# Second attention of a transformer layer pair: 4 KB runs in the probability transfers, query and key parts placed by DMA, side work and maximum moved

**Profile.** How to read it: one execution, slowest core, us unless ns; L and a number is a source line. 1 busy time by engine, 2 the same in 40 slices (tenths; PEclk the granted TensorE clock), 3 DMA queues, 4 the chain that set the end, 5 groups by cost and what they waited for, 6 DMA issues and landing times. The chain is left out here.

```text
span 1625.3 us, 20086 instructions
## 1 busy us (share of the span) xinstructions
PE 1350.3 (83%) x6408; PEld 794.8 (49%) x6408; DVE 1301.4 (80%) x2123; ACT 807.5 (50%) x1324; POOL 142.3 (9%) x157
## 2 busy tenths in 40 slices
PE   6999999875688878787878787878878549999998
PEld 3444444444344434443444344444434237888886
DVE  6788888536887887888878888887887477999998
ACT  2166566633544444554445445554444225666665
POOL 3311222111000000000000000000000001111110
PEclk9899999867798999998989899998989768999999
DMA  5600010001767777877777777777677607666663
GB/s 186 205 28 27 27 53 2 2 1 26 176 158 176 165 165 179 182 168 169 179 162 177 172 181 171 172 181 176 156 161 166 149 15 167 155 154 154 154 154 78
DMA packets 311465, 216.53 MB, mean 133 GB/s; under 512 B 22080, under 2 KB 294080, under 8 KB 307200
## 3 DMA queue, kind: packets, MB, share of 16 engines
q1 hardware_dynamic: 311216, 215.18, 56.8%
q10 hardware_dynamic: 144, 0.07, 0.0%
HBM read 54.07 MB, written 9.96 MB: 39 GB/s over the span
## 5 line engine op out<-in xcount | busy, mean ns | idle before, releaser
L983 ACT ACTIVATE a_probs<-a_scores,a_neg_max 128x1024 f32<-128x1024 f32 x256 | 285.4, 1115 | 241.8 <-DVE a_neg_max L891 240.1
L891 DVE TENSOR_REDUCE a_neg_max<-a_scores 128x1 f32<-128x1024 f32 x256 | 309.9, 1211 | 96.3 <-PE a_scores L821 94.4
L900 DVE STREAM_TRANSPOSE a_turned<-a_probs 128x1024 f32<-128x1024 f32 x256 | 316.2, 1235 | 28.2 <-DMA a_probsT<-a_turned 22.4
L832 PE MATMUL a_out_ps<-a_probsT,a_v 128*64 128x512 f32 x1024 | 279.2, 660 | 54.1 <-issue 53.8
L820 PE MATMUL a_scores<-a_k_hi,a_q 128*128 128x512 f32 x512 | 236.8, 463 | 10.5 <-ACT a_probs L983 5.9
L821 PE MATMUL a_scores<-a_k_lo,a_q 128*128 128x512 f32 x512 | 217.5, 425 | 0.0
L579 ACT ACTIVATE a_probsT<-a_slots 128x1024 f32<-128x1024 f32 (+1 forms) x192 | 153.4, 811 | 113.7 <-PE a_slots L401 112.2
L820 PEld LDWEIGHTS a_scores<-a_k_hi,a_q 128*128 128x128 f32 x512 | 105.6, 206 | 117.5 <-issue 62.2
L832 PEld LDWEIGHTS a_out_ps<-a_probsT,a_v 128*64 128x64 f32 x1024 | 67.2, 146 | 186.4 <-issue 186.4
L1274 ACT ACTIVATE silu<-gate 128x512 f32<-128x512 f32 x132 | 79.0, 599 | 100.6 <-PE gate L1230 100.6
L821 PEld LDWEIGHTS a_scores<-a_k_lo,a_q 128*128 128x128 f32 x512 | 107.1, 209 | 17.6
(11 more groups left out here) (191 smaller groups left out, 2141.9 us busy)
## 6 DMA issues: line engine op xcount, KB each, us to landing
a_probsT<-a_turned SPq DMA_DIRECT2D x1024, 128.0 KB, 2.4
moe_comb<-comb_dram SPq DMA_DIRECT2D x64, 512.0 KB, 6.4
a_k_hi<-a_k_hi SPq DMA_DIRECT2D x64, 128.0 KB, 2.3
a_k_lo<-a_k_lo SPq DMA_DIRECT2D x64, 128.0 KB, 2.3
moe_w<-moe_w_dram SPq DMA_DIRECT2D x33, 192.0 KB, 4.7
a_q<-stacks_dram SPq DMA_DIRECT2D x32, 128.0 KB, 2.7
a_k<-stacks_dram SPq DMA_DIRECT2D x8, 512.0 KB, 4.4
stacks_dram<-a_probsT SPq DMA_DIRECT2D x6, 512.0 KB, 5.2
```

The lines of the kernel that those rows point to most:

```text
L832: last = nc.tensor.matmul(out_ps[rows, :], v[:, s % BATCH, k, rows], probsT[:, (L1_PER * n + h) % plan.RING, k, :], start=k == 0, stop=k = ...
L891: nc.vector.tensor_reduce(neg_max[:, i:i + 1], scores[:, u % plan.SLOTS, :], axis=AX.X, op=ALU.max, negate=True).then_inc(max_ready, 1)
L900: nc.vector.transpose(turned[:, m % plan.TURNED, :, :, t, :].rearrange("p k c i -> p (k c) i"), probs[:, u % plan.PROBS, :].rearrange("p ( ...
L983: nc.scalar.activation(probs[:, u % plan.PROBS, :], scores[:, u % plan.SLOTS, :], ACT.Exp, bias=neg_max[:, j:j + 1], accum_out=sums[:, n % ...
```

**Starting point.**

| | before |
|---|---|
| median of 3 runs (lowest, highest) | 1621.57 us (1619.51, 1627.65) |
| the profiled execution: time, span | 1627.01 us, 1625.3 us |
| 400 to 1280 us of the span, about the second attention: TensorE, VectorE, ScalarE busy | 706.14, 722.41, 429.12 us |
| granted TensorE clock there | 0.90 |
| busy share of the 16 DMA engines there | 0.75, at 170 GB/s |

**Computes.**

```python
x = x + _L1_attn_ref(_layernorm(x, axis=-1), L1_attn_Wq, L1_attn_Wkv, L1_attn_Wo, L1_attn_bo)
...
q = hidden_states @ Wq
kv = hidden_states @ Wkv
k, v = jnp.split(kv, 2, axis=-1)
...
scores = jnp.einsum('bid,bjd->bij', q, k) * scale
probs = jax.nn.softmax(scores, axis=2)
return jnp.einsum('bij,bjd->bid', probs, v)
...
return out @ Wo + bo
```

**Change tried.**

- In `turned` and `probsT` the four bands come ahead of the key tiles, so that a transfer of a quad (still 16 of them, 128 KB each) moves 4 KB runs of 32 partitions instead of eight runs of 512 B for each partition. VectorE's transposition writes the new order, and the values read it.
- ScalarE and VectorE write the high and low part of a piece of q or k in one operation of 128 partitions each, into `part_hi` and `part_lo`, instead of two operations of 64 partitions straight into `q`, `k_hi` and `k_lo`. All four pieces of a step are then placed by transfers: eight for a piece of keys, four for a piece of queries. Before, eight transfers in a step copied the keys to the other half of the partitions.
- The pieces are made in another order (both of the keys first), and pieces, values, spread, mix, divide and add stand at other units.
- VectorE takes the maximum of unit u+2 ahead of the transposition of unit u, instead of that of unit u+1.

```diff
@@ -676,11 +676,11 @@
     UNITS = STEPS * PER_STEP
     PER_BLOCK = L1_PER * TPB
     BLOCKS = UNITS // PER_BLOCK
+    END = UNITS + 2 * PER_BLOCK
     SLOTS, PROBS, TURNED, RING = 3, 2, 2, 3
     PIECES, QK = 6, 4
-    PIECE_AT = [2, 4, 6, 10, 12, 14]
-    VALUES_AT = [[], [], [], [0, 1], [2], [3, 4], [5], [6, 7]]
-    MIX_AT, SPREAD_AT = 1, 0
+    PIECE_AT = [2, 4, 6, 11, 9, 14]
+    VALUES_AT = [[], [], [], [0, 1], [2], [3, 4], [5], [6, 7], [], [], [], [0], [1, 2], [3, 4], [5], [6, 7]]
...
+    def values_at(self, u):
+
+        n = u // self.PER_BLOCK - 1
+        return n, self.VALUES_AT[u % self.PER_STEP] if 0 <= n < self.BLOCKS else []
+
+    def block_at(self, u, first, second):
+
+        n = u // self.PER_BLOCK - 2
+        return n if 0 <= n < self.BLOCKS and u % self.PER_STEP in (first, second) else None
+
+    def divide_at(self, u):
+        return self.block_at(u, 0, 9)
+
+    def mix_at(self, u):
+        return self.block_at(u, 1, 10)
+
+    def add_at(self, u):
+        return self.block_at(u, 1, 10)
+
+    def spread_at(self, u):
+        n, i = divmod(u, self.PER_BLOCK)
+        if u % self.PER_STEP == 8 and 0 <= n - 2 < self.BLOCKS - 1:
+            return n - 2
+        if u % self.PER_STEP == 13 and n - 1 < self.BLOCKS or n == self.BLOCKS and i == 5:
+            return n - 1
...
@@ -708,7 +735,7 @@
     U, QUAD = plan.UNITS, TPB
     HALVES = [slice(0, L1_HD), slice(L1_HD, P)]
     BANDS = [slice(32 * i, 32 * (i + 1)) for i in range(4)]
-    COPIES = QB * L1_PER * 2 * 16
+    KEY, QUERY = 8 * 16, 4 * 16
...
@@ -718,9 +745,10 @@
         side = ctx.enter_context(nc.psum_tensor(name + "_side", [P, HALF], F32))
         q, k_hi, k_lo = (sb(n, [P, BATCH, L1_PER, SEQ], F32R) for n in ("q", "k_hi", "k_lo"))
         v = sb("v", [P, BATCH, KT, P])
+        part_hi, part_lo = sb("part_hi", [P, 2, HALF], F32R), sb("part_lo", [P, 2, HALF], F32R)
         probs = sb("probs", [P, plan.PROBS, SEQ])
-        turned = sb("turned", [P, plan.TURNED, KT, 4, TPB, 32])
-        probsT = sb("probsT", [P, plan.RING, KT, HALF])
+        turned = sb("turned", [P, plan.TURNED, 4, KT, TPB, 32])
+        probsT = sb("probsT", [P, plan.RING, 4, KT, P])
...
@@ -740,7 +769,11 @@
 
         def piece(n):
 
-            return slice(n // 2 * HALF, (n // 2 + 1) * HALF), n % 2
+            return slice(n % 2 * HALF, (n % 2 + 1) * HALF), n < 2
+
+        def placed(s, n):
+
+            return s * (KEY + QUERY) + KEY + QUERY * (n // QB)
...
@@ -757,13 +790,23 @@
                     sp.wait_ge(w_lo_ready, g - 1)
                 sp.dma_start(w[g % 2][:], T["l1_w"][g]).then_inc(w_in[g % 2], 16)
 
-            def copy_keys(s, half):
-                columns = slice(half * HALF, (half + 1) * HALF)
-                sp.wait_ge(qk_taken, plan.QK * s + 2 * half + 2)
+            def place_part(s, n):
+                columns, is_key = piece(n)
+                b = s % BATCH
+                sp.wait_ge(qk_taken, plan.QK * s + n + 1)
                 for h, rows in enumerate(HALVES):
-                    for part in (k_hi, k_lo):
-                        sp.dma_start(part[HALVES[1 - h], s % BATCH, h, columns].bitcast(F32),
-                                     part[rows, s % BATCH, h, columns].bitcast(F32)).then_inc(keys_in, 16)
+                    if is_key:
+                        for to in HALVES:
+                            sp.dma_start(k_hi[to, b, h, columns].bitcast(F32),
+                                         part_hi[rows, n % 2, :].bitcast(F32)).then_inc(part_placed[n % 2], 16)
+                            sp.dma_start(k_lo[to, b, h, columns].bitcast(F32),
+                                         part_lo[rows, n % 2, :].bitcast(F32)).then_inc(part_placed[n % 2], 16)
+                    else:
+                        sp.dma_start(q[rows, b, h, columns].bitcast(F32),
+                                     part_hi[rows, n % 2, :].bitcast(F32)).then_inc(part_placed[n % 2], 16)
+                        sp.dma_start(q[HALVES[1 - h], b, h, columns].bitcast(F32),
+                                     part_lo[rows, n % 2, :].bitcast(F32)).then_inc(
+                            part_placed[n % 2], 16)
...
@@ -771,17 +814,16 @@
                     sp.wait_ge(values_done, (m - plan.RING) // L1_PER + 1)
                 for a, from_band in enumerate(BANDS):
                     for c, to_band in enumerate(BANDS):
-                        sp.dma_start(probsT[to_band, m % plan.RING, :, a * P:(a + 1) * P],
-                                     turned[from_band, m % plan.TURNED, :, c].rearrange("p k t i -> p k (t i)")
-                                     ).then_inc(quad_in[m % plan.RING], 16)
-
-            for half in range(QB):
-                copy_keys(0, half)
+                        sp.dma_start(probsT[to_band, m % plan.RING, a].rearrange("p k i -> p (k i)"),
+                                     turned[from_band, m % plan.TURNED, c].rearrange("p k t i -> p (k t i)")).then_inc(quad_in[m % plan.RING], 16)
+
+            for n in range(plan.QK):
+                place_part(0, n)
             for u in range(U):
                 if (g := plan.weights_at(u, plan.LOAD_AT)) is not None:
                     load_weights(g)
-                if (made := plan.piece_at(u)) is not None and made[1] in (1, 3):
-                    copy_keys(made[0], made[1] // 2)
+                if (made := plan.piece_at(u)) is not None and made[1] < plan.QK:
+                    place_part(*made)
                 if u % QUAD == QUAD - 1:
                     place_quad(u // QUAD)
 
...
@@ -811,8 +854,10 @@
             def score(u):
                 s, qb, h, t = plan.unit(u)
                 if u % plan.PER_STEP == 0:
-                    pe.wait_ge(qk_taken, plan.QK * (s + 1))
-                    pe.wait_ge(keys_in, COPIES * (s + 1))
+                    pe.wait_ge(part_placed[0], placed(s, 2))
+                    pe.wait_ge(part_placed[1], placed(s, 1))
+                if u % plan.PER_STEP == plan.PER_BLOCK:
+                    pe.wait_ge(part_placed[1], placed(s, 3))
                 wait(pe, probs_ready, u - plan.SLOTS + 1)
                 rows = q[:, s % BATCH, h, (qb * TPB + t) * P:(qb * TPB + t + 1) * P]
                 for c in range(0, SEQ, HALF):
@@ -830,7 +875,7 @@
                     wait(pe, attn_ready, n)
                 for h, rows in enumerate(HALVES):
                     last = nc.tensor.matmul(out_ps[rows, :], v[:, s % BATCH, k, rows],
-                                            probsT[:, (L1_PER * n + h) % plan.RING, k, :], start=k == 0, stop=k == KT - 1)
+                                            probsT[:, (L1_PER * n + h) % plan.RING, :, k, :], start=k == 0, stop=k == KT - 1)
                 if k == KT - 1:
                     last.then_inc(values_done, 1)
 
...
-                if i == plan.MIX_AT and n >= 2:
-                    mix(n - 2)
+                n, tiles = plan.values_at(u)
+                for k in tiles:
+                    values(n, k)
+                if (n := plan.spread_at(u)) is not None:
+                    spread(n)
+                if (n := plan.mix_at(u)) is not None:
+                    mix(n)
                 if u < U and (made := plan.piece_at(u)) is not None:
                     s, p = made
                     if p < plan.QK:
@@ -897,21 +941,16 @@
                 if t == 0 and m >= plan.TURNED:
                     before = m - plan.TURNED
                     dve.wait_ge(quad_in[before % plan.RING], 256 * (before // plan.RING + 1))
-                nc.vector.transpose(turned[:, m % plan.TURNED, :, :, t, :].rearrange("p k c i -> p (k c) i"),
-                                    probs[:, u % plan.PROBS, :].rearrange("p (b i) -> p b i", i=32)).then_inc(turned_ready, 1)
+                nc.vector.transpose(turned[:, m % plan.TURNED, :, :, t, :],
+                                    probs[:, u % plan.PROBS, :].rearrange("p (k c i) -> p c k i", c=4, i=32)).then_inc(turned_ready, 1)
 
             def low(s, n, bank):
-                columns, is_key = piece(n)
-                b = s % BATCH
-                dve.wait_ge(qk_hi, L1_PER * (plan.QK * s + n + 1))
-                for h, rows in enumerate(HALVES):
-                    if is_key:
-                        last = nc.vector.tensor_tensor(k_lo[rows, b, h, columns], bank[rows, :],
-                                                       k_hi[rows, b, h, columns].bitcast(F32), ALU.subtract)
-                    else:
-                        last = nc.vector.scalar_tensor_tensor(q[HALVES[1 - h], b, h, columns], bank[rows, :], L1_SCALE,
-                                                              q[rows, b, h, columns].bitcast(F32), ALU.mult, ALU.subtract)
-                last.then_inc(qk_taken, 1)
+                dve.wait_ge(qk_hi, plan.QK * s + n + 1)
+                out, high = part_lo[:, n % 2, :], part_hi[:, n % 2, :].bitcast(F32)
+                if piece(n)[1]:
```

(51 more changed lines are left out.)

**Effect.** Change in run time: +13.5%.

The kernel after takes 1841.87 us (median of 4 runs, 1840.6 to 1844.17) beside 1624.21 us for the kernel before on the same chip: a ratio of 1.1353, 95% interval 1.1316 to 1.139, or 218 us more. 16 steps carry it, 13.6 us each.

The account below looks back on a forecast made before the run. The prediction took the DMA queue, through a ring, to bound the second attention. Its step, estimated at 54 to 62 us, was taken at 60 against 55 before: 16 x 5 = 80 us more, 1700 us, range 1550 to 1750 us.

Parts of the forecast that it names:

- the ring of quads: Second attention: the next quad's 16 transfers follow a block's values, taking 11.53 us on the DMA queue, which paces the stage.
- VectorE's savings: Eight half-height VectorE operations of 689 ns a step become four: 2.8 us a step, 44 us in all, not awaited.
- A run of 4 KB: Transfers on the DMA queue: longer runs make an issue no cheaper, so 0.61 us a transfer is kept.
- The rival: 4 KB runs issue at 467 ns, queue needs 44 us a step, VectorE paces at about 50, kernel 1545 us; faster 0.34.
- The maximum two units ahead: VectorE in the second attention: taking the maximum earlier only fills idle time; no cost given.
- 88 transfers back to back: DMA queue, per step: part copies grow from 8 to 24 beside 64 for quads; 54 us as the lower estimate.
- the ring's sum of 62 us: Upper estimate of a step: half step placing keys 34 us, other half 28 us, with issues, landings and late query part.
- the step is taken at 60 us: Step length chosen between the 54 and 62 us estimates, against 55 us before: 16 x 5 = 80 us more.
- 4 us for the late query part: Half step without key placing: wait until the late query part is ready, before 36 transfers of 22 us.
- twice 2.4 us for landings: In each half step, 2.4 us from the queue's last issue until the last transfer has landed.

**Why the time rose, and where the prediction went wrong.**

**The main cause.** The change places all parts of q and k by transfers: 24 in a step where there were 8 key copies, so that the one SyncE queue issues 88 transfers in a step instead of 72. One of them, from partitions to partitions, held this queue for about 0.64 us with the gap behind it, with 128 KB as with 32 KB. The quads of probabilities, for which TensorE waits, are issued on the same queue behind the parts, and they come late: TensorE stood still for 12.22 us before one block's values. The placing, added to the kernel before with the new order of the pieces and nothing else, cost 150 us (1773.5 us beside 1623.0 us). With the placing taken out of the kernel after, 175 of its 218 us were gone (1667.0 us). That for the parts it is the number of issues on one queue was shown by moving a quarter of the bytes in as many transfers (1839.9 us, no change; 596 ns an issue in place of 597 ns). Issuing the same transfers from GpSimd agrees (1706.8 us, 135 us less), with the second cause removed as well.

**The second cause.** In the queue's program the fourth part of a step stands ahead of a quad that is ready before it, and the change makes this part at unit 11, behind the stalled values. The queue stood still 9.7 us a step for it; with the two exchanged the kernel took 1779.2 us, 63 us less. Taking out the placing and moving it to GpSimd remove this wait too, so beside the exchanged kernel they are worth 112 us and 72 us.

**The rest.** With the two exchanged, all of the change (1779.2 us) costs about what the placing costs added to the kernel before (1773.5 us). But with the parts back and the rest kept, the kernel lost 54 us to the kernel that differs from before in the 4 KB runs alone (1667.0 and 1612.5 us). That belongs to the new places, the new order of the pieces and the maximum two units ahead, together; which of them is open, and the losses do not simply add up. The trace of the kernel after bears on the maximum: behind a stall of TensorE the maximum of a unit waits for scores (14.34 us) with the transposition of an earlier unit behind it in VectorE's program. That this costs anything is argued only.

Point by point:

- *The queue paces the stage through the ring of quads (a quad's transfers wait for the values of an older block, and these for their own quads), and VectorE's savings bring nothing.* Right. VectorE's busy time fell by 52 us, and no run shows any of it in the time.
- *A run of 4 KB leaves an issue at about 0.61 us.* Right: 591 ns for the quads, 597 ns for the parts; with the gaps to the next issue it is 0.63 to 0.65 us. Over 88 issues the gaps make 3.2 us a step that the forecast left out (56.9 us for 88 x 0.61 = 53.7 us).
- *The rival, that 4 KB runs are issued at 467 ns and the kernel gets faster.* Did not come about. The copy of two rows that takes 467 ns was no guide to a transfer of 32 partitions. The runs alone gained 10.5 us.
- *The maximum two units ahead only fills idle time.* Not tested by itself. In the kernel without the placing, the maximum, the new places and the new order of the pieces cost 54 us together, and the forecast put all three at nothing.
- *88 transfers back to back, 54 us, are a lower bound, the ring's sum of 62 us an upper one, and the step is taken at 60 us.* This is the step that failed. The step measured 69.0 us, 9.0 us more, and 16 x 9.0 = 144 us are about the whole miss (1700 forecast, 1842 measured). The 62 us were no upper bound. Beside the issues they held 8.8 us: 4 us for the late query part and twice 2.4 us for landings. In the trace the queue stands still for 12.1 us: 9.5 us for the fourth part and 2.6 us for the first. The term that was too small is the 4 us for the late query part, for which the forecast named no row: 7.7 us passed from the start of the stalled values (940.72) to the part's first transfer (948.41), for these values, the projection behind them, ScalarE's high part, and a maximum and a transposition that VectorE does ahead of the low part. The landing ahead of these values took 1.8 us where 2.4 us was forecast; the other 2.6 us are a wait for the low part of the first part, where the forecast had 2.4 us for a landing. The stillness is 3.3 us more than the forecast's 8.8 us, and with the 3.2 us of gaps it makes 6.5 us of the 9.0. The other 2.5 us come of leaning towards the lower bound, which has no wait at all. The upper end of the range, 1750 us, rested on the same 62 us.

The Trainium skill, page "DMA: Bandwidth & Descriptors", section "Anatomy of one DMA — SWDGE (gpsimd) path", puts the sequencer's dispatch of a transfer on GpSimd's path at about 50 ns and calls descriptor generation small and variable. Here one issue held GpSimd for 0.52 us, and the measurement decides. On SyncE, where the change puts them, one held the queue for 0.60 us: the cost of issuing was the main cost of the change.

The Trainium skill, page "SBUF — State Buffer", section "Door 1: The DMA port swizzle (why `[64,N]` ≈ `[32,N]`)", says that 32 and 64 partitions at the lower end reach the same 8 of 16 ports, with about 218 GB/s as their limit. With one queue the trace shows rates below it (207 GB/s at a busy share of 0.92 from 951 to 971 us of the kernel after), with two queues 240 GB/s in a stretch of 4 us. That a quarter of the bytes left an issue at 596 ns shows that such a limit did not set the pace of the part issues. For the quads no run shows it, as none moved fewer bytes in them.

**What to carry to other kernels.**

Count the transfers that one queue issues in a period and price each by its measured issue, not by its bytes: replacing a 0.69 us vector operation on half the partitions by a few transfers is a loss where that queue feeds the critical engine. Then walk through the queue's program in order, and look at what stands ahead of each critical transfer; whatever depends on the engine that waits for this transfer belongs behind it. In this ring the sum of the issues was a floor and the waits came on top, so an estimate between the floor and the sum with its waits was too low.

**What was unexpected of the hardware.**

- On SyncE the issue time of a transfer between 32 or 64 partitions hardly depended on what it moved: 618 ns for 256 runs of 512 B, 591 ns for 32 runs of 4 KB, 597 ns for 64 runs of 2 KB, and 596 ns for 64 runs of 512 B. Only the copy of two rows was issued in less, in 467 ns.
- GpSimd issued the same transfers in 0.52 us each, and while it did, SyncE's own took 1.18 us each instead of 0.63 us. Two queues were not twice the rate: the stage went from 168 to 193 GB/s.
- A busy share of the DMA engines says little of whether transfers pace a kernel: it was 0.75 before, 0.74 after, and 0.60 with a quarter of the part bytes at the same time as after.
- TensorE's granted clock over the stage was 0.82 where it was 0.90 before. Around the stall of 12.22 us it fell from 1.00 (2.4 GHz) to 0.50 (1.2 GHz) at about 927.5, some 1 us ahead of the stall, 1.5 us behind an idle time of 1.83 us. It stayed at 0.50 through the stall and for 3.7 us of busy TensorE behind it, and was 1.00 again from 944.8; a score product took 0.62 us at 944.07 and 0.39 us at 944.77. Over the whole kernel the same matmuls were busy for 25 us more (1375.1 and 1350.3 us). How much of this lies on the path is not separated.
